# Self attention: which engine copies the weighted values and the sums out of their PSUM bank

**Trace summary.** How to read it: one execution, slowest core, us unless ns; L and a number is a source line. 1 busy time by engine, 2 the same in 40 slices (tenths; PEclk the granted TensorE clock), 3 DMA queues, 4 the chain that set the end, 5 groups by cost and what they waited for, 6 DMA issues and landing times. The chain is left out here.

```text
span 3417.6 us, 60506 instructions
## 1 busy us (share of the span) xinstructions
PE 3042.5 (89%) x25663; PEld 1385.9 (41%) x25663; DVE 2587.0 (76%) x2577; ACT 2451.8 (72%) x3030; POOL 232.3 (7%) x323
## 2 busy tenths in 40 slices
PE   4789999996978999998778999999587999999678
PEld 3644333333744333333554333333473433333345
DVE  4757888887556888888584888888675788888823
ACT  3319999995416999996533999998541899999520
POOL 1000000000000000000000000000000000000000
PEclk9899999997988999999789999999698999999879
DMA  0004555552001555554000465555100355555389
GB/s 29 1 0 87 121 125 126 118 126 79 1 0 38 128 116 120 126 118 124 14 0 1 112 131 115 124 124 114 63 1 0 75 115 122 125 119 126 87 301 353
DMA packets 66033, 325.12 MB, mean 95 GB/s; under 512 B 15489, under 2 KB 15905, under 8 KB 34513
## 3 DMA queue, kind: packets, MB, share of 16 engines
q0 software_dynamic: 36608, 251.67, 33.2%
q1 hardware_dynamic: 27984, 60.97, 5.3%
q10 hardware_dynamic: 1152, 8.39, 0.6%
HBM read 64.69 MB, written 21.43 MB: 25 GB/s over the span
## 5 line engine op out<-in xcount | busy, mean ns | idle before, releaser
L1282 DVE TENSOR_TENSOR S<-S,ring 128x2048 f32<-128x2048 f32 x736 | 1687.0, 2292 | 245.4 <-ACT ring L1262 197.2
L1262 ACT ACTIVATE ring<-ps 128x1536 f32<-128x1536 f32 x1024 | 1486.0, 1451 | 0.0
L1183 PE MATMUL ps<-ring,V 128*32 128x512 f32 x8192 | 1084.8, 606 | 0.0
L1256 ACT ACTIVATE ring<-ps 128x512 f32<-128x512 f32 x1024 | 614.1, 600 | 30.5 <-PE ps L1172 29.3
L1172 PEld LDWEIGHTS ps<-qhi,khi 32*128 32x128 f32 x4096 | 196.9, 182 | 895.6 <-ACT ring L1256 858.7
L1172 PE MATMUL ps<-qhi,khi 32*128 32x512 f32 x4096 | 520.8, 498 | 38.8 <-ACT ring L1256 30.8
L1172 PE MATMUL ps<-qlo,khi 32*128 32x512 f32 x4096 | 416.5, 393 | 0.0
L1172 PE MATMUL ps<-qhi,klo 32*128 32x512 f32 x4096 | 414.6, 393 | 0.0
L1183 PEld LDWEIGHTS ps<-ring,V 128*32 128x32 f32 x8192 | 165.8, 108 | 386.4 <-issue 363.0
L1157 POOL DMA_DIRECT2D M<-ring x192 | 161.3, 840 | 1462.1 <-ACT ring L1262 779.5
L849 PE MATMUL ps<-C,XT 128*128 128x512 f32 x512 | 220.8, 593 | 5.8 <-DVE C L765 5.8
(11 more groups left out here) (252 smaller groups left out, 2450.8 us busy)
## 6 DMA issues: line engine op xcount, KB each, us to landing
M<-ring POOLq DMA_DIRECT2D x224, 1024.0 KB, 7.3
W<-in_L_ffn_weight_dram POOLq DMA_DIRECT2D x16, 1024.0 KB, 9.5
W<-in_L_ffn_weight_dram SPq DMA_DIRECT2D x16, 1024.0 KB, 14.3
X<-in_x_dram SPq DMA_DIRECT2D x20, 512.0 KB, 5.0
t_scratch<-X SPq DMA_DIRECT2D x4, 2048.0 KB, 8.2
inverse_over_qlo<-zi_scratch SPq DMA_DIRECT2D x112, 64.0 KB, 4.2
tin<-t_scratch SPq DMA_DIRECT2D x3, 2048.0 KB, 12.7
out_dram<-tin ACTq DMA_DIRECT2D x6, 1024.0 KB, 5.9
```

What stands on the lines that cost most here:

```text
L1183: last = nc.tensor.matmul(ps[h * D:(h + 1) * D, 7, :], V[:, kt, h * D:(h + 1) * D], PR[:, t % PBUFS, h * BANK:(h + 1) * BANK], start=(kt = ...
L1256: nc.scalar.activation(PR[:, t % PBUFS, 0:BANK], ps[:, 0, :], ACT.Exp, scale=SCALE1).then_inc(sem("exp_done"), 1)
L1262: nc.scalar.activation(PR[:, t % PBUFS, BANK:H * BANK], ps[:, s:s + 3, :].rearrange("p a n -> p (a n)"), ACT.Exp, scale=SCALE1).then_inc(s ...
L1282: nc.vector.tensor_tensor(dst, dst, PR[:, t % PBUFS, :], ALU.add).then_inc(sem("tile_added"), 1)
```

**Old kernel.**

- time, median of 3 runs: 3416.27 us (3414.92 to 3420.13)
- the profiled execution: time, span: 3419.31 us, 3417.6 us
- busy: TensorE, VectorE, ScalarE: 3042.5, 2587.0, 2451.8 us
- wide exp (L1262), ScalarE: 1024 of 1451 ns
- narrow exp (L1256), ScalarE: 1024 of 600 ns; idle before them 30.5 us in all
- adds into S (L1282), VectorE: 736 of 2292 ns; idle before them 245.4 us in all
- copy of the weighted values (L1240), ScalarE: 32 of 597 ns; 17.7 us idle before 28 of them, for the values matmuls
- copy of the sums (L1244), ScalarE: 28 of 600 ns; 9.6 us idle before them, for the sums matmuls

**Task.**

```python
scores = jnp.einsum('bhnd,bhmd->bhnm', q, k) * scale
att = jax.nn.softmax(scores, axis=-1)
out = jnp.einsum('bhnm,bhmd->bhnd', att, v)
out = jnp.transpose(out, (0, 2, 1, 3)).reshape(b, n, e)
return out @ W_proj + b_proj
```

**Patch.** Between two blocks both copies become VectorE's `tensor_copy`. VectorE takes the weighted values after its add of the new block's tile 1, and the sums after its add of tile 3 (tile 2 is one of those that a DMA adds). The waits that each copy has stay. The last block's weighted values are still copied by ScalarE.

```diff
             @block_.scalar
             def _(act):
-                def take_weighted(i):
-                    act.wait_ge(sem("pv_done"), (i + 1) * NT)
-                    nc.scalar.activation(heads_of(i), ps[:, 7, :], ACT.Copy).then_inc(sem("weighted_out"), 1)
-
-                def take_sums(i):
-                    act.wait_ge(sem("block_summed"), i + 1)
-                    nc.scalar.activation(inverse_of(i), ps[:, 7, :], ACT.Copy).then_inc(sem("sums_out"), 1)
-
...
-                    if i and kt == VALUES_BEHIND:
-                        take_weighted(i - 1)
-                    if i and kt == FIRST_VALUES:
-                        take_sums(i - 1)
...
-                take_weighted(NC - 1)
+                act.wait_ge(sem("pv_done"), T)
+                nc.scalar.activation(heads_of(NC - 1), ps[:, 7, :], ACT.Copy).then_inc(sem("weighted_out"), 1)
 
             @block_.vector
             def _(dve):
...
+                def take_weighted(i):
+                    dve.wait_ge(sem("pv_done"), (i + 1) * NT)
+                    nc.vector.tensor_copy(heads_of(i), ps[:, 7, :]).then_inc(sem("weighted_out"), 1)
+
+                def take_sums(i):
+                    dve.wait_ge(sem("block_summed"), i + 1)
+                    nc.vector.tensor_copy(inverse_of(i), ps[:, 7, :]).then_inc(sem("sums_out"), 1)
+
...
                     if kt in ADDED:
                         add_tile(t)
+                    if i and kt == VALUES_BEHIND - 2:
+                        take_weighted(i - 1)
+                    if i and kt == VALUES_BEHIND:
+                        take_sums(i - 1)
```

**Outcome.** New time over old: 0.9975, so close to no change.

With the change the kernel takes 3408.5 us (median of 10 runs, 3406.82 to 3414.6) against 3417.99 us before (median of 10 runs, 3414.92 to 3422.49). The ratio is 0.9975, 95% interval 0.9965 to 0.9984: the kernel became faster by 0.16% to 0.35%, or 5.5 to 12 us.

A forecast was written before the change was run, and what follows sets the result against it. The prediction took waits at 28 block boundaries to decide: ScalarE is freed, but TensorE then waits for VectorE's sums copy. About 0.1 us times 28 gave 3 us gained, hence 3413 us, range 3407 to 3419.

The forecast's parts named there:

- ScalarE's wide exp of tile 3 would start 0.94 us earlier: At a block boundary: without ScalarE's copies, the fourth tile's wide exp starts near 531.8 instead of 532.7 us.
- the first one, of the weighted values, fits into idle time: At a block boundary: VectorE's 0.69 us copy fits its 2.01 us idle between adds; sums matmuls start about 0.1 us later.
- the second copy is held up by the add: At a block boundary: the sums copy queues behind VectorE's 2.29 us add, ending near 536.2 instead of 535.57 us.
- the next scores, of tile 6, would come 6.1 us after the mark: At a block boundary: values matmuls, ahead of these scores, end at about 537.4 us, against 537.45 before.
- The sum: Over 28 block boundaries in self attention: each gains 0.05 to 0.15 us, about 0.1 times 28, 3 us.
- within 0.2%: Whole kernel: time changes by no more than 0.2% either way; chance 0.76.
- the case that was given a chance of 0.17: Whole kernel: faster by over 0.2%; chance 0.17.
- The feared slow side: At block boundaries: VectorE reaches the sums copy 0.3 us later, TensorE stands still; 28 x 0.2, about 6 us, 3422 us.

**Why the prediction was right about the mechanism and short in the size.**

The main cause of the measured outcome is one trade at each of the 28 block boundaries: ScalarE, rid of its two copies, reaches the narrow exp of the new block's tile 5 0.86 us earlier, counted from the narrow exp of its tile 3 (the mark), but the copy of the sums, now queued behind VectorE's 2.29 us add of tile 3, ends 0.57 us later against that mark, and TensorE stands still 0.40 us for it. TensorE's scores of tile 6, which have to come after both, start 0.25 us earlier at an ordinary boundary. Putting the copy ahead of that add, with nothing else altered, took the boundary's gain from 0.25 to 0.72 us and the kernel from 3408.5 to 3395.61 us.

- That ScalarE's wide exp of tile 3 would start 0.94 us earlier: right. It follows its narrow exp by 0.49 us in the changed kernel, against 1.43 before.
- That VectorE's copy takes 0.69 us and the first one, of the weighted values, fits into idle time: right, 692 and 683 ns. The sums matmuls were to start about 0.1 us later for it; they start 1.69 us after the mark, against 1.70 before.
- That the second copy is held up by the add, which ends about 4.2 us after the mark: right; the add ended 4.26 us after it, and the copy 4.86, where 4.9 was forecast. The Trainium skill, PSUM — Partial Sum Buffer, section "Engine vs sequencer instructions", says: "ScalarE/VectorE/GpSimdE queues are strict FIFO." The trace agrees: the sums matmuls, which the copy needs, were over near 535.9, and it started only at 536.44, as the add ended.
- That the next scores, of tile 6, would come 6.1 us after the mark: this is the step that was mis-sized. They came after 5.92. The forecast put the values matmuls 5.0 us after the mark, 0.1 us after the copy, and took the scores to follow 1.1 us behind, by the 1.06 us that their record shows. They started after 4.92 us, 0.06 us after the copy, and the scores followed 1.00 us behind them: the ends of matmuls are modelled, and consecutive groups overlap in the records. These are two errors of about 0.1 us each, but the gain of 0.1 us that was forecast was the small difference of two large shifts.
- The sum: 28 times 0.1, or 3 us, was forecast; the boundaries gave 5.2 us in the traces. This is less than 28 times 0.25, because one of the seven boundaries of an image gains nothing (its block takes 63.16 to 63.19 us instead of 63.13) and another about half. At one that gains nothing ScalarE stands idle for 0.24 us before its narrow exp of tile 3, for no wait that the profile shows; why it does so there is open.
- The time: 3413 us was forecast, in 3407 to 3419, with "within 0.2%" as the likeliest case. It is 3408.5 us, 0.25% faster, which is the case that was given a chance of 0.17, with an interval (0.16% to 0.35%) that reaches to both sides of 0.2%. Of the 9.5 us, the traces place 5.2 at the boundaries, near the 3 that were forecast. The rest is not shown to come from the change, so that the time stands near the low end of the range is not explained by the mechanism alone.
- The feared slow side, VectorE reaching the sums copy later than reckoned, is real where the weighted values stay on ScalarE: with the sums alone moved, the wide exp of tile 3 and with it VectorE's add came late, TensorE waited 1.33 us for the copy, and the kernel took 3437.57 us, 19.5 more than before.
- Neither copy gives anything alone. With only the weighted values moved, the kernel took 3421.84 us and the scores of tile 6 came 6.17 us after the mark, as before: ScalarE's gain turned into 1.20 us of waiting for the sums matmuls.

**What to carry to other kernels.**

When a short copy moves to another engine, the price is its place in that engine's queue more than its duration: here 0.69 us instead of 0.60 hardly counted, and standing behind a 2.29 us add cost two thirds of the gain (0.47 of 0.72 us at a boundary). Put what other engines wait for ahead of work that can wait, even if the engine then idles for it. And when a gain is the difference of two shifts, take both from start to start in the timeline, not from recorded durations.

**What the runs showed of the hardware.**

The handover between engines is short. In the changed kernel VectorE's copy of the sums ended at 537.12 and TensorE's matmuls started at 537.18. A VectorE instruction that needs nothing from the one ahead of it started some 0.08 us before the recorded end of that one (536.44 against 534.23 + 2.29; with the sums alone moved, 537.44 against 535.23 + 2.29).

The first block of an image, with no boundary in it, does not always take the same time: 60.83 us from its first add to the next block's in image 3 of the kernel before, 64.1 us in image 2. The granted clock of TensorE differs there. The windows around the start of the block in images 2 and 3 of the kernel before (busy us and count of each engine, granted clock, DMA share, GB/s):

```profile
core 0: us, PE busy (x) PEld busy (x) DVE busy (x) ACT busy (x) POOL busy (x), PEclk, DMA share, GB/s
1076.00:1094.00 18.00, 15.16 (x123) 6.40 (x123) 8.60 (x4) 14.67 (x15) 0.56 (x1) 0.62 0.16 59
1876.00:1894.00 18.00, 12.54 (x141) 5.56 (x140) 8.44 (x4) 16.32 (x19) 1.15 (x2) 1.00 0.16 59
```

The granted clock is 0.62 of full speed on average in the one, a mix of 1.2 and 2.4 GHz, and 1.00, the full 2.4 GHz, in the other. In the 6 us ahead of the block's first scores matmuls (at 1076.1 in image 2, at 1878.9 in image 3) TensorE was busy 4.07 us in both, at full clock in both; then the clock fell in image 2 and stayed up in image 3. What makes the difference is not shown. The kernel after shows 64.1 us in image 1 and 60.8 in images 2 to 4. Such a step of 3.3 us is as large as much of what separates single executions of one kernel, and it is why the blocks' periods, and not two spans, carry the reading here. The end moves as well: from the last reciprocal of the fourth image's attention to the end of the span the kernel after took 225.0 us and the kernel before 221.0 us, in a stretch whose work is the same in both. The profiled spans of the two kernels differ by 5.3 us, nearly what the boundaries give, but that is chance: the four first blocks together took 246.6 us after and 252.4 before, and against these 5.7 us stand the 4.1 of the end and 1.6 more ahead of the first block.
